# Value matmuls inside the last iteration, pass B logits as row tiles with one-row potentials, and evacuations of pass A and of q moved

### Which function is being tuned?

```python
q, k, v = (proj(Wq, bq), proj(Wk, bk), proj(Wv, bv))          # b, H=8, l=2048, D=64
logits = jnp.einsum('bhqd,bhkd->bhqk', q, k) / jnp.sqrt(jnp.float32(D))
def body(_, la):
    la = la - logsumexp(la, axis=-1, keepdims=True)
    la = la - logsumexp(la, axis=-2, keepdims=True)
    return la
log_alpha = jax.lax.fori_loop(0, N_ITERS, body, logits)       # N_ITERS = 20
attn = jnp.exp(log_alpha)
out = jnp.einsum('bhqk,bhkd->bhqd', attn, v)
```

### Which lines change?

- Values: in the last iteration of a head TensorE does the four value matmuls of a tile in the place where the other iterations do its row sums, into banks 6 and 7; VectorE scales `vals` tile by tile, two tiles behind. Bank 6 then belongs to the values, so the fresh logits of that iteration alternate between two banks (4, 5) instead of three.
- Pass B: the logits of a half tile come from `kd` and `qd` as two 64-row matmuls, one in each half of the partitions, and the potentials are added by two matmuls of one row each (`ones` against rows 32c of `qq`), accumulated in the same banks. Only the latter wait for the potential, at the first two half tiles.
- Pass A: ScalarE evicts a job's result after the half tile at which TensorE made it, not two half tiles later.
- q: TensorE waits for the eviction of the former head's values after the q projection, not ahead of it, and ScalarE evicts q in two halves, each on its own semaphore.

```diff
         JOB_AFTER = (4, 8, 12, 16)
-        JOB_STORED_AFTER = (6, 10, 14, 18)
+        JOB_STORED_AFTER = (4, 8, 12, 16)
         V_AFTER = (20, 22, 24, 26)
...
                 pe.wait_ge(dup_ready, 6 * (n + 1))
-                pe.wait_ge(out_stored, n + 1)
                 for c in range(NC):
...
                                      xT[:, c * CH:(c + 1) * CH], start=True, stop=True)
-                last.then_inc(qd_made, 1)
+                    if c % 2:
+                        last.then_inc(qd_made, 1)
+                pe.wait_ge(out_stored, n + 1)
                 for c in range(NC):
...
             def pass_a(n):
-                pe.wait_ge(qd_stored, n + 1)
                 for m in range(2 * NT):
                     t, half = m // 2, m % 2
+                    if m < 2:
+                        pe.wait_ge(qd_stored, 2 * n + m + 1)
                     if m < 2:
...
                     t, half = m // 2, m % 2
+                    if m >= 3:
+                        pe.wait_ge(b_done, 2 * NT * n + m - 2)
+                    if m == 2:
+                        pe.wait_ge(row_stored, NC * (n + 1))
+                    for c in (2 * half, 2 * half + 1):
+                        low = HD * ((c + half) % 2)
+                        rows, out = slice(low, low + HD), banks[:, 2 * (m % 3) + c % 2, :]
+                        pe.matmul(out, kd[rows, t * P:(t + 1) * P], qd[rows, c * CH:(c + 1) * CH], start=True, stop=False)
                     if m < 2:
                         pe.wait_ge(row_stored, NC * n + 2 * half + 2)
-                    if m >= 3:
-                        pe.wait_ge(b_done, 2 * NT * n + m - 2)
-                    for c in range(2):
-                        columns = slice((2 * half + c) * CH, (2 * half + c + 1) * CH)
-                        last = pe.matmul(banks[:, 2 * (m % 3) + c, :], kk[:, t * P:(t + 1) * P], qq[:, columns],
-                                         start=True, stop=True)
-                    last.then_inc(b_ready, 1)
+                    for c in (2 * half, 2 * half + 1):
+                        row, out = slice(32 * c, 32 * c + 1), banks[:, 2 * (m % 3) + c % 2, :]
+                        pe.matmul(out, ones[row, :], qq[row, c * CH:(c + 1) * CH], start=False,
+                                  stop=True).then_inc(b_ready, 1)
                     if half and t >= 2:
...
 
-            def fresh_logits(i, done, lu, j, c):
+            def fresh_logits(i, done, lu, j, c, buffers):
                 if lu < NC:
                     pe.wait_ge(row_ready, NC * i + c + 1)
-                if lu >= 3:
-                    pe.wait_ge(unit_done, done + lu - 2)
-                pe.matmul(banks[:, 4 + lu % 3, :], kk[:, j * P:(j + 1) * P], qq[:, c * CH:(c + 1) * CH],
+                if lu >= buffers:
+                    pe.wait_ge(unit_done, done + lu - buffers + 1)
+                pe.matmul(banks[:, 4 + lu % buffers, :], kk[:, j * P:(j + 1) * P], qq[:, c * CH:(c + 1) * CH],
                           start=True, stop=True).then_inc(unit_ready, 1)
 
-            def iteration(i, done, wdone, u, last_iteration):
+            def values(j, first, last_one):
+                for c in range(NC):
+                    last = pe.matmul(banks[HD * (c % 2):HD * (c % 2) + HD, 6 + c // 2, :], vals[:, j, :],
+                                     expo[:, j, c * CH:(c + 1) * CH], start=first, stop=last_one)
+                return last
+
+            def iteration(i, done, wdone, u, n, last_iteration):
                 pe.wait_ge(urow_ready, i + 1)
...
                     for lu, (r, jj, c) in todo[LEAD[k]:LEAD[k + 1]]:
-                        fresh_logits(i, done, lu, jj, c)
-                    pe.wait_ge(w_ready, wdone + k + 1)
-                    if not last_iteration:
+                        fresh_logits(i, done, lu, jj, c, 2 if last_iteration else 3)
+                    if last_iteration:
+                        pe.wait_ge(v_scaled, NT * n + k + 1)
+                        last = values(j, k == 0, k == NT - 1)
+                    else:
+                        pe.wait_ge(w_ready, wdone + k + 1)
                         last = rowsum(j, k == 0, k == NT - 1)
-                if not last_iteration:
-                    last.then_inc(rowsum_ready, 1)
-
-            def values(n):
-                pe.wait_ge(v_scaled, n + 1)
-                for t in range(NT):
-                    for c in range(NC):
-                        last = pe.matmul(banks[HD * (c % 2):HD * (c % 2) + HD, c // 2, :], vals[:, t, :],
-                                         expo[:, t, c * CH:(c + 1) * CH], start=(t == 0), stop=(t == NT - 1))
-                last.then_inc(out_made, 1)
+                last.then_inc(out_made if last_iteration else rowsum_ready, 1)
 
...
                             i = n * FAST + q * PERIOD + u
-                            iteration(i, n * UNITS_PER_HEAD + q * UNITS[PERIOD] + UNITS[u], NT * (i + n + 1), u, False)
+                            iteration(i, n * UNITS_PER_HEAD + q * UNITS[PERIOD] + UNITS[u], NT * (i + n + 1), u, n, False)
                     i = n * FAST + FAST - 1
-                    iteration(i, n * UNITS_PER_HEAD + FAST // PERIOD * UNITS[PERIOD], NT * (i + n + 1), 0, True)
-                    values(n)
+                    iteration(i, n * UNITS_PER_HEAD + FAST // PERIOD * UNITS[PERIOD], NT * (i + n + 1), 0, n, True)
 
...
                 act.wait_ge(bias_scaled, 3 * (n + 1))
-                act.wait_ge(qd_made, n + 1)
-                act.activation(qd[:, :], flat(banks, 0, NC), ACT.Identity, bias=bqd_scaled[:, :],
-                               scale=HD ** -0.5).then_inc(qd_stored, 1)
+                for half in range(2):
+                    columns = slice(2 * CH * half, 2 * CH * (half + 1))
+                    act.wait_ge(qd_made, 2 * n + half + 1)
+                    act.activation(qd[:, columns], flat(banks, 2 * half, 2), ACT.Identity, bias=bqd_scaled[:, :],
+                                   scale=HD ** -0.5).then_inc(qd_stored, 1)
 
...
                     act.wait_ge(unit_ready, done + lu + 1)
-                    act.activation(expo[:, j, c * CH:(c + 1) * CH], banks[:, 4 + lu % 3, :], ACT.Exp,
+                    act.activation(expo[:, j, c * CH:(c + 1) * CH], banks[:, 4 + lu % buffers, :], ACT.Exp,
                                    bias=expbias[:, j:j + 1], accum_out=parts[:, r, c:c + 1]).then_inc(unit_done, 1)
...
                             i = n * FAST + q * PERIOD + u
-                            iteration(i, n * UNITS_PER_HEAD + q * UNITS[PERIOD] + UNITS[u], NT * (i + n + 1), u)
+                            iteration(i, n * UNITS_PER_HEAD + q * UNITS[PERIOD] + UNITS[u], NT * (i + n + 1), u, 3)
                     i = n * FAST + FAST - 1
-                    iteration(i, n * UNITS_PER_HEAD + FAST // PERIOD * UNITS[PERIOD], NT * (i + n + 1), 0)
+                    iteration(i, n * UNITS_PER_HEAD + FAST // PERIOD * UNITS[PERIOD], NT * (i + n + 1), 0, 2)
                     act.wait_ge(out_made, n + 1)
                     act.wait_ge(out_free, n + 1)
-                    act.activation(outT[:, :, :].rearrange("p c n -> p (c n)"), flat(banks, 0, 2),
+                    act.activation(outT[:, :, :].rearrange("p c n -> p (c n)"), flat(banks, 6, 2),
                                    ACT.Copy, scale=1.0 / FAST_LIFT).then_inc(out_stored, 1)
...
                     t, half = m // 2, m % 2
-                    dve.wait_ge(b_ready, 2 * NT * n + m + 1)
+                    dve.wait_ge(b_ready, 4 * NT * n + 2 * m + 2)
                     dve.tensor_reduce(negmax[:, half, t:t + 1], flat(banks, 2 * (m % 3), 2), AX.X, ALU.max,
...
                     dve.reciprocal(w[:, j:j + 1], total[:, u % 2, j:j + 1]).then_inc(w_ready, 1)
+
+                def scale_values(k):
+                    how, j = tiles[k]
+                    dve.wait_ge(w_ready, NT * (i + n + 1) + k + 1)
+                    dve.tensor_scalar(vals[:, j, :], vals[:, j, :], FAST_LIFT, w[:, j:j + 1], ALU.mult,
+                                      ALU.mult).then_inc(v_scaled, 1)
 
...
                         inverse(k - 1)
+                    if last_iteration and k >= 2:
+                        scale_values(k - 2)
                 inverse(NT - 1)
+                if last_iteration:
+                    scale_values(NT - 2)
+                    scale_values(NT - 1)
 
...
                             iteration(n * FAST + q * PERIOD + u,
-                                      n * UNITS_PER_HEAD + q * UNITS[PERIOD] + UNITS[u], u)
-                    iteration(n * FAST + FAST - 1, n * UNITS_PER_HEAD + FAST // PERIOD * UNITS[PERIOD], 0)
-                    dve.wait_ge(w_ready, NT * ITERS * (n + 1))
-                    dve.tensor_scalar(wlift[:, :], w[:, :], FAST_LIFT, None, ALU.mult).then_inc(wlast_ready, 1)
-                    dve.wait_ge(wlast_ready, n + 1)
-                    dve.tensor_tensor(vals[:, :, :], vals[:, :, :],
```

(11 more changed lines are left out.)

### What does the profiler show before the change?

The page is one execution under the profiler, slowest core; times in us unless marked ns, Lnnn a source line. Parts: engine busy times, 40 slices in busy tenths (PEclk is TensorE's granted clock), DMA queues, the critical chain, the costliest instruction groups (busy, mean ns, idle before and its releaser), DMA issues. The chain is left out here.

```text
span 13310.6 us, 179850 instructions
## 1 busy us (share of the span) xinstructions
PE 11782.1 (89%) x58882; PEld 3696.6 (28%) x58882; DVE 9960.1 (75%) x16538; ACT 7944.9 (60%) x14595; POOL 6065.8 (46%) x1899
## 2 busy tenths in 40 slices
PE   6666898989999898989899998989898999989897
PEld 2222322222222222222222222222222222222223
DVE  7777686877778686868777786868687777868684
ACT  2223475666667575756666675757566666757573
POOL 3322263644536262636445362626364453626262
PEclk6666899999999999999999999999999999999997
DMA  0000000000000000000000000000000000000001
GB/s 13 5 5 5 6 1 3 1 3 1 3 1 1 3 1 3 1 3 1 5 2 3 1 1 3 1 3 1 3 1 3 1 3 2 1 3 1 3 1 41
DMA packets 44101, 48.39 MB, mean 4 GB/s; under 512 B 14884, under 2 KB 35886, under 8 KB 41774
## 3 DMA queue, kind: packets, MB, share of 16 engines
q1 hardware_dynamic: 43094, 35.39, 0.9%
HBM read 20.70 MB, written 14.68 MB: 3 GB/s over the span
## 5 line engine op out<-in xcount | busy, mean ns | idle before, releaser
L540 DVE SCALAR_TENSOR_TENSOR f_expo<-f_expo,f_banks 128x2048 f32<-128x2048 f32 x2736 | 6193.6, 2272 | 325.1 <-ACT f_ub L408 324.6
L591 POOL TENSOR_TENSOR f_expo<-f_expo,f_ub 128x2048 f32<-128x2048 f32 x1216 | 5530.0, 4588 | 1966.4 <-ACT f_ub L408 1966.4
L299 PE MATMUL f_banks<-f_expo,f_w 128*1 128x512 f32 x38912 | 4430.8, 592 | 36.5 <-DVE f_w L494 36.5
L308 PE MATMUL f_banks<-f_qq,f_kk 128*128 128x512 f32 x7296 | 3729.5, 647 | 16.8 <-DVE f_qq L526 11.8
L413 ACT ACTIVATE f_expo<-f_expo,f_floor 128x2048 f32<-128x2048 f32 x1216 | 2428.1, 1998 | 605.0 <-POOL f_expo L591 604.8
L419 ACT ACTIVATE f_expo<-f_banks,f_expbias 128x512 f32<-128x512 f32 x3648 | 2494.7, 691 | 466.7 <-PE f_banks L308 340.3
L308 PEld LDWEIGHTS f_banks<-f_qq,f_kk 128*128 128x128 f32 x7296 | 1355.6, 200 | 2410.7 <-issue 1225.7
L587 POOL TENSOR_TENSOR f_expbias<-f_expbias,f_lntotal 128x3 f32<-128x3 f32 x304 | 59.7, 196 | 4092.4 <-ACT f_lntotal L400 4092.4
L299 PEld LDWEIGHTS f_banks<-f_expo,f_w 128*1 128x1 f32 x38912 | 859.2, 83 | 3365.6 <-issue 2429.4
L526 DVE TENSOR_TENSOR f_qq<-f_qq,f_lnrow 1x512 f32<-1x512 f32 x1216 | 847.0, 697 | 896.7 <-ACT f_lnrow L403 866.4
L286 PE MATMUL f_banks<-f_qq,f_kk 128*128 128x512 f32 x2048 | 1016.5, 632 | 61.6 <-ACT f_expo L393 34.8
(11 more groups left out here) (207 smaller groups left out, 6202.6 us busy)
## 6 DMA issues: line engine op xcount, KB each, us to landing
head_out<-f_outT SPq DMA_DIRECT2D x32, 256.0 KB, 3.2
o_heads_T<-head_out SPq DMA_DIRECT2D x8, 1024.0 KB, 10.5
m_x_tok<-in_x SPq DMA_DIRECT2D x8, 256.0 KB, 2.6
xn_T<-m_xnT SPq DMA_DIRECT2D x8, 256.0 KB, 2.0
partial<-m_fin SPq DMA_DIRECT2D x8, 256.0 KB, 2.2
f_xT<-xn_T SPq DMA_DIRECT2D x2, 1024.0 KB, 5.1
o_base<-partial SPq DMA_DIRECT2D x8, 256.0 KB, 3.4
out<-o_done SPq DMA_DIRECT2D x8, 256.0 KB, 2.3
```

The lines of the kernel that those rows point to most:

```text
L299: last = pe.matmul(banks[32 * c:32 * c + 1, 7, :], w[:, j:j + 1], expo[:, j, c * CH:(c + 1) * CH], start=first, stop=last_one)
L308: pe.matmul(banks[:, 4 + lu % 3, :], kk[:, j * P:(j + 1) * P], qq[:, c * CH:(c + 1) * CH], start=True, stop=True).then_inc(unit_ready, 1)
L540: dve.scalar_tensor_tensor(out=expo[:, j, :], in0=expo[:, j, :], scalar=FAST_FLOOR, in1=flat(banks, 0, NC), op0=ALU.max, op1=ALU.mult, acc ...
L591: pool.tensor_tensor(expo[:, j, :], expo[:, j, :], ub[:, :], ALU.mult).then_inc(product_ready, 1)
```

### What were the times without the change?

| what | value |
|---|---|
| time, median of 2 runs | 13314.23 us (13309.91 to 13318.54) |
| the profiled execution: its own time, span | 13312.41 us, 13310.6 us |
| mean granted TensorE clock | 0.919 of full speed |
| PE busy | 11782.1 us (89%) |
| DVE busy | 9960.1 us (75%) |
| ACT busy | 7944.9 us (60%) |
| POOL busy | 6065.8 us (46%) |
| value matmuls (L331) of all heads: first and last start | 2158.1 and 13157.5 us |

### What was predicted before the run?

It took a head's end as bound by TensorE waiting, then by TensorE alone. Gains of 216 (values), 19 (q projection), 64 (pass A) and 25 us (pass B's start) summed to 324 us, so 12990 us, range 12890 to 13080.

### Faster or slower?

Change in run time: +1.3%.

| kernel | median us | lowest to highest | ratio to the kernel before (95% interval) |
|---|---|---|---|
| before | 13314.23 | 13309.91 to 13318.54 | |
| changed | 13486.65 | 13454.32 to 13518.98 | 1.0132 (1.0111 to 1.0152) |

What follows compares the result with a forecast made beforehand.

Steps and rivals of the forecast that it cites:

- No gain and no loss for each tile of pass B, and 25 us at its start: Pass B: no gain per tile; 1 to 2 us a head at the start, where logits no longer await the potential.
- the strongest way to a slower kernel: Pass B: thin one-row matmuls halve the clock, about 4 us on each of 256 tiles, near 14000 us; slower overall 0.06.
- Logits and potentials, one after the other, take what a half tile took before: Pass B: 0.95 us for a 64-row pair plus 1.14 us for four one-row matmuls, about the old half tile's 1.9 us.
- the potentials of one half run beside the logits of the next: Pass B: if its halves overlap, the time is 100 us less than forecast.
- The values go into the idle time of the last iteration, 13.5 us a head, and 1.2 us for q: Last iteration: value matmuls fill TensorE's 14.17 us idle, 216 us in 16 heads; q projection skips a 1.21 us wait, 19 us.
- 3604 and 32.2 us: Last iteration: values start near 3604, then at most 29.4 us of values and 2.8 us for the three units left.
- VectorE's tiles run ahead: Last iteration: once values start, only TensorE's own time counts, as VectorE's tiles stay ahead of it.
- the 14.7 us that were forecast: Head's end: the forecast gain a head from the last broadcast to the next projection.
- Pass A, 3 to 4.5 us a head: Pass A: three waits of 1.01 us for the previous job's store vanish and ScalarE's order improves, about 64 us in all.

### Why was the prediction wrong?

The main cause of the measured outcome: in pass B the potentials moved from a row of the 128-row matmuls into matmuls of their own that use one row of the array, and with those TensorE was granted half its clock for about half of the stage (0.74 of full speed on the mean of the heads, 0.97 before). Pass B grew from 86.9 to 116.5 us a head, 474 us in 16 heads, against 267 us that the other parts of the change saved. Shown by runs: with the old pass B put back the kernel took 13022 us; with the new pass B alone in the kernel before, 13791 us; and with the one-row matmuls widened to 32 rows by zero weights, all else equal, 13083 us at a clock of 0.98 to 1.00 in pass B instead of 0.63 to 0.78. The rows are thus worth 404 us (13487 less 13083); the rest of pass B's loss, some 60 us, is the longer order of its matmuls: so much slower was the kernel with 32 rows than the one with the old pass B.

- *No gain and no loss for each tile of pass B, and 25 us at its start.* This is the step that failed: the sum put each tile's cost at nothing, with every duration in pass B taken at the full clock. The fall of the clock was named as the strongest way to a slower kernel, at half clock throughout and about 4 us a tile; it came for a part of each pass B, 1.6 us a tile (the 16 passes B together took 1864 us with one row and 1449 us with 32, and have 256 tiles). A slower kernel was given 6 chances in 100, with no reason stated. The price of the one-row matmuls was read from the broadcast at the head of each iteration, whose four took 1.14 us, the full clock, in 291 of 304 iterations of the kernel before. That row was no evidence for pass B: it is a short stretch between long ones of 128-row matmuls, while in pass B one-row matmuls take two fifths of TensorE's time (2.1 of 5.2 us a tile at the full clock). Nor did the start gain by not waiting for the potential: from the transposition of the potentials to the first row sums it is 16.0 us in every head with 32 rows, and it was 15.9 us before in the six heads that started pass B at the full clock and 18.9 to 19.0 us in the other ten. What the start gained there, 1.9 us on the mean, was clock.
- The Trainium skill, TensorE: Matmul & The Clock Gate, section What's actually happening, states that the gate sets the clock by how busy the array has been recently. The records here are busy for 106.48 of 109.96 us of a pass B whose mean clock is 0.78, so a high busy share in the profile did not mean the full clock.
- *Logits and potentials, one after the other, take what a half tile took before.* Off by a smaller size. At full clock a pair followed by a pair of other height costs 1.06 us start to start; two equal pairs in pass A cost 0.86 ((2.85 - 1.13) / 2). So TensorE's four pairs and the row sums make 5.2 us a tile, more than the 4.79 us of the old loop. With 32 rows, at nearly full clock, pass B took 90.6 us a head against 86.6 with the old matmuls (85.0 in heads where those had the full clock too), and the kernel 60 us more. Nor did the potentials of one half run beside the logits of the next, which the prediction had priced at 100 us: pairs of 1.13 us start 1.06 us apart.
- The Trainium skill, TensorEngine Tiling (Array Packing), section Key Properties, states that a change of the tiling mode drains TensorE. The 0.2 us at each change of tile height agree with it; no run here shows what they consist of.
- *The values go into the idle time of the last iteration, 13.5 us a head, and 1.2 us for q.* Right in mechanism, too large: 10.3 us were measured. (The terms that were given, 3604 and 32.2 us, end at 3636.2 and not at 3635.5, so they make 12.8 us.) The step that was mis-sized is "VectorE's tiles run ahead": in every head three of the first scalings took 2.3 to 4.4 us instead of 0.23, each until a GpSimd product ended, and TensorE waited for them. With a form of the scaling that also writes a sum and has one factor less the stretch fell from 46.9 to 42.5 us, 14.6 us less than before, and the kernel without the new pass B from 13022 to 12938 us; so the 14.7 us that were forecast were there to be had. Part of them is the clock's, which the sum did not name: before, TensorE stood idle for 14.17 us and did the first 3.6 us of the value matmuls at 1.2 GHz (third head), and the stretch's mean clock rose from 0.88 to 1.00.
- The Trainium skill, SBUF — State Buffer, section Who interferes with whom, states that a tensor_scalar without an accumulator output can take the ports that VectorE shares with GpSimd, and that the later of the two is blocked until the other ends. Trace and run agree.
- *Pass A, 3 to 4.5 us a head.* Right, and more than forecast: 6.5 us. Four waits of 1.01 us are gone, not three (the first value projection had waited too), and job to job went from 7.77 to 6.69 us. The stretch of narrow value projections also ran at a higher clock, which brought the mean clock of pass A from 0.93 to 0.97.

Open: how thick a matmul must be (only 1 and 32 rows were run), whether the added rows must carry data (they streamed what stands in `qq`: 31 rows of features for two of the four column blocks, two rows for the third, none for the fourth), and why the clock falls in some tiles and not in others (pass B took 110 to 134 us in different heads of one execution).

### What carries over to other kernels?

Before a matmul of many rows is split into one of many and one of a few, ask what the granted clock will be in a stage made largely of thin ones; a short thin stretch that runs at full speed in the profile does not answer it. If a thin matmul must stay, fill its rows with zero weights: here it cost no time (a pair took 1.13 us at the full clock with one row and with 32) and won 404 us. And when a small VectorE operation moves beside long GpSimd work, price it by GpSimd's instruction, 2.3 to 4.4 us here and not 0.23, or look for a form that does not wait; here the form that also writes a sum did not.

### What was not expected of the hardware?

TensorE can be busy for 97% of a stage and be granted 0.78 of its clock there; with the same instructions on 32 rows instead of one it was granted 0.98 to 1.00, and row sums of 128 rows and one output column, 11.34 us in a row, had 1.00. A change between pairs of matmuls of 64 and of 1 or 32 rows cost 0.2 us (1.06 us start to start instead of 0.86, in float32 with 512 columns). A VectorE scaling of 128x64 took up to 4.43 us beside GpSimd's products, and 0.26 us in the form that also sums.
